# A four-layer graph network on one core: node blocks centred by TensorE, equality masks by transfer, and new engine orders in the first attention stage

## The edit

In the lane, the host lays the node blocks of this stage out turned (`xT`), in groups of 128 rows by two nodes of 64 features, and TensorE multiplies them by the centring matrix into PSUM. The two VectorE operations that summed and subtracted are gone; ScalarE squares, and VectorE scales, out of the one PSUM tile `pXT`, into which the turned result also goes. The mask that raises the running maximum at a new target was made by ScalarE from `same`; it is now made once in the first stage as bfloat16, written to DRAM, and read back by a transfer that spreads one row over 128 partitions, two per step. The edge tile `N1` has a column of ones beside each 128 columns, so that one multiplication of 129 columns does what one of 128 and one of a single column did. The order of work on TensorE, ScalarE, VectorE and the DMA queue is new: the halves are interleaved one by one, and the lane's work goes with r rather than with q.

```diff
+        k.gate = k.dram("gate", (EP + CE,), BF16)
...
+                sp.wait_ge(gated, 2)
+                sp.dma_start(k.gate[0:EP].rearrange("(q e) -> q e", e=2 * P), gate[:, :]).then_inc(gate_out, 16)
+                sp.dma_start(row(k.gate[EP:EP + CE], CE), gate_end[:, :]).then_inc(gate_out, 16)
...
+                v.tensor_scalar(gate[:, :], k.sameq[:, :], BIG, -BIG, ALU.mult, ALU.add).then_inc(gated, 1)
+                v.memset(gate_end[:, :], -BIG).then_inc(gated, 1)
...
+def after(eng, sem, value):
+
+    if not isinstance(value, int) or value > 0:
+        eng.wait_ge(sem, value)
...
+class TurnedLane:
+
+
+    def __init__(self, nc, g, k, xT, count):
+        self.nc, self.k, self.xT, self.count = nc, k, xT, count
+        F = NODE_ROWS * C
+        self.XT = [[g.sb(f"nx{w}{b}", [P, F]) for b in range(2)] for w in range(2)]
+        self.Z = [g.sb(f"nz{b}", [P, NODE_ROWS // 2 * (P + 1)]) for b in range(2)]
+        self.Q = [g.sb(f"nq{b}", [P, F]) for b in range(2)]
+        self.ZT = [g.sb(f"nzt{b}", [P, F]) for b in range(2)]
+        self.st = [g.sb(f"nst{b}", [P, 2, NODE_ROWS]) for b in range(2)]
+        self.pXT = g.ps("pXT", [P, F])
+        self.x_in = [g.pair(f"x_in{w}_") for w in range(2)]
+        self.x1_out, self.turned_out = g.pair("x1_out"), g.pair("turned_out")
+        self.d = {n: g.sem("d_" + n) for n in ("cen", "sq", "sumsq", "ln", "dev", "norm", "gram", "turned", "flat")}
+
...
+    def sp_load(self, sp, i, w):
+        for b in range(2):
+            if not isinstance(i, int) or i >= 2:
+                sp.wait_ge(self.d["cen"], 2 * i + (b - 3))
+            sp.dma_start(self.XT[w][b][:, :], one_block(self.xT, 2 * i + b)).then_inc(self.x_in[w][b], 16)
+
+    def sp_store(self, sp, i, b):
+        sp.wait_ge(self.d["norm"], last_of(i, b))
+        sp.dma_start(groups(node_rows(self.k.x1, 2 * i + b, P), NODE_ROWS // 2), self.twos(b))\
+            .then_inc(self.x1_out[b], 16)
+
...
+    def pe_center(self, pe, i, w, b):
+        pe.wait_ge(self.x_in[w][b], 8 * i + (8 if w else 16))
+        after(pe, self.d["flat"], 2 * i + b)
+        for n in range(NODE_ROWS // 2):
+            s = self.nc.tensor.matmul(self.pXT[:, n * P:n * P + P], self.XT[w][b][:, n * P:n * P + P],
+                                      self.k.center[:, :], start=True, stop=True)
+        s.then_inc(self.d["cen"], 1)
+
+    def act_square(self, act, i, b):
+        d = self.d
+        act.wait_ge(d["cen"], last_of(i, b))
+        after(act, d["sumsq"], 2 * i + (b - 1))
+        self.nc.scalar.activation(self.Q[b][:, :], self.pXT[:, :], ACT.Square).then_inc(d["sq"], 1)
+
+    def dve_sumsq(self, dve, i, b):
+        d = self.d
+        dve.wait_ge(d["sq"], last_of(i, b))
+        after(dve, d["dev"], 2 * i + (b - 1))
+        self.nc.vector.tensor_reduce(out=self.st[b][:, 0, :], in_=groups(self.Q[b][:, :], NODE_ROWS),
+                                     op=ALU.add, axis=AX).then_inc(d["sumsq"], 1)
+
+    def act_dev(self, act, i, b):
+        s, d, st = self.nc.scalar, self.d, self.st[b]
+        act.wait_ge(d["sumsq"], last_of(i, b))
+        s.activation(st[:, 0, :], st[:, 0, :], ACT.Ln, scale=1.0 / C, bias=self.k.eps[:, 0:1]).then_inc(d["ln"], 1)
+        act.wait_ge(d["ln"], last_of(i, b))
+        after(act, d["norm"], 2 * i + (b - 1))
+        s.activation(st[:, 1, :], st[:, 0, :], ACT.Exp, scale=-0.5).then_inc(d["dev"], 1)
+
+    def dve_norm(self, dve, i, b):
+        d = self.d
+        dve.wait_ge(d["dev"], last_of(i, b))
+        if not isinstance(i, int) or i >= 1:
+            dve.wait_ge(d["gram"], 2 * i + (b - 1))
+            dve.wait_ge(self.x1_out[b], 16 * i)
+        self.nc.vector.tensor_tensor(
+            self.twos(b).rearrange("p n (h f) -> p n h f", h=2),
+            self.pXT[:, :].rearrange("p (n h f) -> p n h f", h=2, f=C),
+            self.st[b][:, 1, :].rearrange("p (n h) -> p n h", h=2).unsqueeze(3)
+            .to_broadcast([P, NODE_ROWS // 2, 2, C]), ALU.mult).then_inc(d["norm"], 1)
+
+    def pe_turn(self, pe, i, b):
+        d = self.d
+        pe.wait_ge(d["norm"], last_of(i, b))
+        for n in range(NODE_ROWS // 2):
+            s = self.nc.tensor.transpose(self.pXT[:, n * P:n * P + P], self.Z[b][:, n * (P + 1):n * (P + 1) + P],
+                                         self.k.ident[:, :])
+        s.then_inc(d["turned"], 1)
+
+    def pe_gram(self, pe, i, b, pG):
+        pe.wait_ge(self.d["norm"], last_of(i, b))
+        for n in range(NODE_ROWS // 2):
+            rows = self.Z[b][:, n * (P + 1):(n + 1) * (P + 1)]
+            s = self.nc.tensor.matmul(pG, rows[:, 0:P], rows, start=False, stop=False, skip_group_check=True)
+        s.then_inc(self.d["gram"], 1)
+
...
-        lane = NodeLane(nc, g, k, a["x"], 0, ITERS)
+        lane = TurnedLane(nc, g, k, a["xT"], ITERS)
...
+                def gates(q, w):
+                    for b in range(2):
+                        if again(q):
+                            sp.wait_ge(e["maxed"], 2 * q + (b - 3))
+                        sp.dma_start(anew[w][b][:, :], row(k.gate[bass.ds((2 * q + b) * CE + 1, CE)], CE)
+                                     .to_broadcast([P, CE])).then_inc(gate_in[w][b], 16)
+
+                def sources(r, b):
+                    sp.wait_ge(e["norm"], last_of(r, b))
+                    for n in range(2):
+                        sp.dma_start(one(by_chunk(k.t1), 2 * r + (b + 2 * ITERS))[:, 2 * n:2 * n + 2, :],
+                                     groups(N1[b][:, n * (P + 1):n * (P + 1) + P], 2)).then_inc(s1_out[b], 16)
+
+                def targets(r, b):
+                    sp.wait_ge(e["znorm"], last_of(r, b))
+                    sp.dma_start(one(by_chunk(k.d1), 2 * r + b), groups(Z[b][:, :], CT)).then_inc(d1_out[b], 16)
+
+                def step(q, r, w, more=True):
+                    if q is not None and more:
+                        gates(q + 1, 1 - w)
+                        lane.sp_load(sp, q + 1, 1 - w)
                     if r is not None:
                         for b in range(2):
-                            sp.wait_ge(e["znorm"], last_of(r, b))
-                            sp.dma_start(one(by_chunk(k.d1), 2 * r + b), groups(Z[b][:, :], CT)).then_inc(d1_out[b], 16)
-
-                def step(q, r, w, more=True):
-                    if q is not None and more:
-                        lane.sp_load(sp, q + 1, 1 - w)
-                    if r is not None:
-                        lane.sp_store(sp, r)
-                    edges(q, r)
-                    if r is not None:
-                        lane.sp_store_turned(sp, r)
-
+                            lane.sp_store(sp, r, b)
+                            sources(r, b)
+                            if b == 0:
+                                lane.sp_store_turned(sp, r, 0)
+                        for b in range(2):
+                            targets(r, b)
+                        lane.sp_store_turned(sp, r, 1)
+
+                gates(0, 0)
...
+                def moments(r, b):
+                    pe.wait_ge(e["norm"], last_of(r, b))
+                    for n in range(CT // 2, CT):
+                        m = N1[b][:, n * (P + 1):(n + 1) * (P + 1)]
+                        i = t.matmul(pG[:, 0, :], m[:, 0:P], m, start=False, stop=False, skip_group_check=True)
+                    i.then_inc(e["gram"], 1)
 
                 def step(q, r, w):
                     if q is not None:
-                        for b in range(2):
-                            pe.wait_ge(got[w][b], seen(q, w, 32 * CT))
-                            if q >= 2:
-                                pe.wait_ge(e["ratio"], 2 * q - 2)
-                            elif q == 1:
-                                pe.wait_ge(e["sq"], last_of(0, b))
-                            for n in range(CT):
-                                i = t.transpose(pA[b][:, n * P:n * P + P], W[q % RING][b][:, n * P:n * P + P], k.ident[:, :])
-                            i.then_inc(e["turned"], 1)
-                        z = k.z[:, q * CE:(q + 1) * CE]
-                        rows = low, high
-                        for b in range(2):
-                            pe.wait_ge(e["ends"], last_of(q, b))
-                            reuse(pe, e["diffs"], 2 * q)
-                            t.matmul(pL[b][:, :], k.w_logit[:, :], XF[b][:, :], start=True, stop=False,
-                                     skip_group_check=True)
-                        for b in range(2):
-                            for n in range(CT):
-                                i = t.matmul(pA[b][:, n * P:n * P + P], XF[b][:, n * P:n * P + P], k.center[:, :],
-                                             start=True, stop=True)
-                            i.then_inc(e["shown"], 1)
-                        for b in range(2):
-                            reuse(pe, e["weighed"], 2 * q)
-                            t.matmul(pV[b][:, :], k.w_value[:, :], XF[b][:, :], start=True, stop=False,
```

(176 more changed lines are left out.)

280 lines of the change are left out of this document (149 added, 131 removed).

## The computation

```python
x = _layernorm(x + L0(src, dst, x, edge_attr))
# L0:
d = gelu(layer_norm(gelu(layer_norm(coords @ Wd1 + bd1)) @ Wd2 + bd2))
logits = (x @ W1)[target] - (x @ W2)[source] + d
e = exp(logits - segment_max(logits, target)[target])
a = e / segment_sum(e, target)[target]
out = segment_sum(a * ((x @ W3)[source] + d), target)
# then a mean aggregation with batch norm, a scalar attention and three graph
# convolutions with a softmax; each ends in x = _layernorm(x + ...)
```

## Baseline

| | before |
|---|---|
| time, median of 3 runs | 3082.28 us |
| span of the profiled execution | 3092.1 us |
| TensorE busy | 2467.6 us (80%) |
| VectorE busy | 2304.0 us (75%) |
| ScalarE busy | 1817.8 us (59%) |
| GpSimd busy | 1864.4 us (60%) |
| instructions | 54755 |

### Its profile

The page is one execution under the profiler, slowest core; times in us unless marked ns, Lnnn a source line. Parts: engine busy times, 40 slices in busy tenths (PEclk is TensorE's granted clock), DMA queues, the critical chain, the costliest instruction groups (busy, mean ns, idle before and its releaser), DMA issues. The chain is left out here.

```text
span 3092.1 us, 54755 instructions
## 1 busy us (share of the span) xinstructions
PE 2467.6 (80%) x14217; PEld 1678.4 (54%) x14217; DVE 2304.0 (75%) x4327; ACT 1817.8 (59%) x4100; POOL 1864.4 (60%) x1959
## 2 busy tenths in 40 slices
PE   3986787776777799699957599997999799987662
PEld 1554555555666677455525466665666566643331
DVE  5568999998677588678877567774444488899995
ACT  2896777776222388577741256662333477777773
POOL 4756777700777300188851377775777687836666
PEclk9998888888799888798877889997999799999995
DMA  3343445433687688533324756554555334323331
GB/s 93 83 120 94 119 130 133 127 94 100 178 231 228 162 180 179 123 110 103 99 60 107 176 143 169 168 155 135 146 144 144 98 109 119 111 84 90 98 89 34
DMA packets 745066, 391.68 MB, mean 127 GB/s; under 512 B 518724, under 2 KB 650799, under 8 KB 744944
## 3 DMA queue, kind: packets, MB, share of 16 engines
q1 hardware_dynamic: 693756, 332.28, 39.4%
q0 software_dynamic: 51200, 58.03, 7.6%
HBM read 215.54 MB, written 175.61 MB: 126 GB/s over the span
## 5 line engine op out<-in xcount | busy, mean ns | idle before, releaser
L1373 POOL DMA_INDIRECT g_W<-t,g_cols x400 | 459.9, 1150 | 132.2 <-issue 101.3
L467 POOL DMA_INDIRECT fr_W<-in_x,fr_idx x400 | 416.7, 1042 | 153.4 <-issue 109.1
L1373 POOL DMA_INDIRECT ou_W<-t,ou_cols x200 | 224.9, 1124 | 58.6 <-issue 47.4
L3201 POOL DMA_INDIRECT out<-ou_F,ou_ways x200 | 208.7, 1043 | 75.7 <-issue 51.2
L3628 POOL DMA_INDIRECT de_V<-t,de_cols x200 | 217.0, 1085 | 53.3 <-issue 40.9
L1373 POOL DMA_INDIRECT me_W<-t,me_cols x200 | 199.9, 999 | 58.1 <-issue 47.7
L1080 PE MATMUL at_pL<-at_XF,w_logit 128*128 128x512 f32 x100 | 92.4, 1078 | 98.4 <-ACT at_XF L1135 98.4
L1363 POOL COPY de_cols<-pos 128x8 int32 (+1 forms) x25 | 7.3, 293 | 260.1 <-POOLq L88 260.0
L3135 DVE TENSOR_TENSOR g_Z<-g_pD,dinv 128x256 f32<-128x256 f32 x50 | 21.2, 425 | 136.4 <-PE g_pD L3054 132.7
L954 ACT ACTIVATE me_nzt<-me_pXT 128x512 f32<-128x512 f32 x47 | 28.1, 597 | 151.3 <-PE me_pXT L937 111.4
L1595 PE MATMUL ou_pH<-ou_H,w 128*128 128x512 f32 x188 | 103.3, 675 | 14.1 <-ACT ou_H L1589 11.1
(11 more groups left out here) (644 smaller groups left out, 8331.7 us busy)
## 6 DMA issues: line engine op xcount, KB each, us to landing
mg_y<-wanted SPq DMA_DIRECT2D x50, 256.0 KB
at_nx<-in_x SPq DMA_DIRECT2D x50, 256.0 KB
x<-at_nz SPq DMA_DIRECT2D x50, 256.0 KB
x1T<-at_nzt SPq DMA_DIRECT2D x50, 256.0 KB, 2.5
t<-up_X SPq DMA_DIRECT2D x100, 128.0 KB
t<-g_HS SPq DMA_DIRECT2D x50, 256.0 KB
t<-g_HD SPq DMA_DIRECT2D x50, 256.0 KB
g_D<-t SPq DMA_DIRECT2D x50, 256.0 KB
```

Source lines behind the costliest of these rows:

```text
L467: self.nc.gpsimd.indirect_dma_start(out=self.W[w][b][:, (2 * t + h) * C:(2 * t + h + 1) * C], out_offset=None, in_=self.table, in_offset=b ...
L1373: nc.gpsimd.indirect_dma_start(out=slot(w, b, t), out_offset=None, in_=table, in_offset=bass.IndirectOffsetOnAxis(ap=cols[w][:, c:c + 1], ...
L3201: nc.gpsimd.indirect_dma_start(out=out, out_offset=bass.IndirectOffsetOnAxis(ap=ways[w][:, c:c + 1], axis=0), in_=F[w][b][:, t * C:(t + 1) ...
```

## On the chip

Run time went down by 2.7%.

The kernel took 3011.06 us (median of 4 runs, 3003.04 to 3013.81) against 3084.37 us before (4 runs, 3074.97 to 3088.06). The ratio of the runs compared is 0.9727 with a 95% interval of 0.9689 to 0.9765: 2.7% faster, 84 us by the ratio and 73 us by the medians. The medians lie inside the forecast's range; the ratio applied to the 3082.28 us of before gives 2998 us, just under it. A forecast of 3027 us, a gain of some 57 us, was too small. One of the ten executions of the kernel before with the masks by transfer took 7884.59 us, at a mean granted clock of 0.435, and is left out of all numbers.

What follows compares the result with a forecast made beforehand. VectorE bounds the first attention before, TensorE after: 18.0 us a step saves 2.4 us in about 24 steps, 57 us; pipeline filling and mask write cost about 2 us. Forecast 3027 us, between 3003 and 3062.

Steps and rivals of the forecast that it cites:

- The limit before: First attention stage, kernel before: VectorE binds, busy 96.6 of 100 us, 19.7 us of a 20.38 us step.
- VectorE's new work: First attention stage: sum and subtraction leave both node blocks, 2.7 us a step less, leaving VectorE 17.0 us.
- TensorE's new work: First attention stage: centring adds 2.9 us a step, single-column products save 1.1 us; TensorE at 18.0 us becomes busiest.
- part of it comes back: TensorE in the first attention: some added work returns if its wait for ScalarE, 40.3 us in ten steps, shrinks; unsized.
- The new orders cannot reach the bound in full: First attention stage: node blocks pass serially through one PSUM tile, twice a step, so the busiest engine's bound is missed.
- The strongest way to a slower kernel: Serial pass through the PSUM tile sets a 21.5 us step, costing 28 us, ending at 3110 us; chance of slower 0.04.

Runs made afterwards that it cites:

- The same filling: Changed kernel with 15 useless TensorE products in the edge stage's 4.0 us gap: 3013.98 us; with the running maxima also in one tile: 3012.20 us.

## Looking back

### Why the gain was right in kind and too small in size

**The limit before: right.** The forecast said that VectorE bounds the stage of the first attention. With four of its operations made small, the changed kernel's step fell from 17.07 to 15.88 us, and VectorE went from 98.9 to 94.6 us busy of 100 while TensorE went to 98. VectorE set the step to that point. Before the change it was not quite alone: it waited 0.4 us of 20.49 in each step for TensorE's slow products.

**VectorE's new work: right.** The forecast took 2.7 us off VectorE's 19.7 us a step and had 17.0 us left; the trace shows 16.9 of a step of 17.1 us. Putting the centring back on VectorE, with all the rest of the change kept, made the step 19.59 us and the stage 513.5 us, against 17.07 and 452.1. So the centring by TensorE is the main cause of the gain: 61.4 of the 83.7 us that the stage lost (535.8 to 452.1 us).

**TensorE's new work: the step that failed.** The forecast gave TensorE 16.2 us of old work, 2.9 us for the new centring and 1.1 us less for the products with a single column: 18.0 us, above VectorE's 17.0, and took 18.0 us as the likeliest step. The measured step is 17.07 us with TensorE 16.0 us busy, less than VectorE's 16.9, so VectorE and not TensorE set the step. The sum carried a half-speed clock over into the new kernel. Before, TensorE waited 4.0 us in each step (40.3 us in ten) for ScalarE's copy, the granted clock was 0.83 over the stage, and the products right behind the wait filled 3.78 us (logits) and 2.95 us (centring) of a step; afterwards they fill 2.10 and 1.95 us at a granted clock of 1.00. That is 2.7 us a step in the old 16.2 us that a half-speed clock had put there. The new centring, priced by the slow rows at 2.9 us, is 2.1 us a step (16 instructions; 184 of them take 24.3 us). These two, 2.7 and 0.8 us, would bring the forecast's 18.0 us down to 14.5 us; 16.0 us were measured. Of the 1.5 us between them 0.4 us is longer times of the other groups, and some 1.0 us is that the groups overlap less in the record: added up from 500 to 602.4 us they take 19.1 us a step before, with 16.3 us busy, and 17.8 us after, with 16.0 us busy. Why they overlap less was not found out. That the wait was the cause was shown on the kernel before: with three useless products put into the wait and nothing else changed, the mean of a logits product fell from 1101 to 618 ns and that of a centring product from 361 to 275 ns, the granted clock rose to 1.00, and the step took 19.90 instead of 20.49 us. The forecast did name this return ("part of it comes back"), but kept it out of its number. Its caution about TensorE was sound in part: with the edges centred twice, 16 more products a step on TensorE alone, the step grew from 17.07 to 17.79 us. But TensorE was busy for 95.8 of 100 us and not full; VectorE waited 0.8 us a step for ScalarE, which waited 1.3 us for TensorE.

**"The new orders cannot reach the bound in full": wrong here.** The forecast took steps to lose time to the serial pass of the node blocks through a single PSUM tile, though its 18.0 us is the bare bound of TensorE and holds no such loss. VectorE idles 0.2 us of 17.1 in the new orders. The two blocks together hold the tile for 15.0 us of a step, so the pass fits, with 2.1 us to spare. The strongest way to a slower kernel, a serial pass of 21.5 us, did not occur.

**What the rest of the change brought.** With the centring taken back out, 22.3 us of the stage's gain remained (535.8 to 513.5 us), 0.90 us a step, which the forecast did not count. The clock's return belongs to this part and not to the centring: with VectorE centring again the granted clock was still 0.97 and a logits product took 612 ns. In the old orders its return alone is worth 11.4 us, as the filled wait on the kernel before shows (535.8 to 524.4 us). The masks by transfer are worth 9.0 us in the new orders (461.1 us with ScalarE's copies back) and nothing in the old ones (536.0 us). Joining the product of ones to its neighbour brought nothing (452.8 us without it). The clock's 11.4 us and the masks' 9.0 us come from different orders, so they do not add up to the 22.3 us for certain, and what the orders are worth by themselves was not measured.

**The sum.** 20.49 - 17.07 = 3.42 us a step, over 24 steps 82 us, against 83.7 us in the stage and 84 us by the ratio of times. The forecast's 2.4 us a step fell short by 0.93 us for the step taken as 18.0 and by 0.11 us for the old step, read from a single pair of scans as 20.38.

**Differences that the change did not make.** The edge stage ended 12 us later and the code behind the attention stage ran 19 us shorter in the first trace after. Running the changed kernel again gave 239.4 us for the first (249.8 before it, 237.7 in the kernel before) and 2306.5 us for the second (2299.4 and 2318.6), and thirteen traces of all the kernels scatter over 236.0 to 254.6 and 2299.4 to 2327.3 us. Only the attention stage's time repeats (452.1 and 452.7 us).

### What to carry to other kernels

Before a duration goes into a sum for TensorE, look at the granted clock of the stretch it was read in and at the wait ahead of it: if the change removes that wait, price old and new products by rows at the clock that will hold then. Compare the new work of every engine with the new work of the limit, not with the old step; here 0.4 us a step more on TensorE was free (17.06 us), while 16 more products, 1.0 us more of its busy time, cost 0.7 us a step though it was not full. So look, too, at who waits for the engine that gets the work. A copy or a mask off the path costs nothing under one order of instructions and 9 us under a tighter one, so its worth is measured in the orders that will ship.

### What the hardware showed that was not expected

- Useless products made a kernel faster: with three in TensorE's wait of 4.0 us, the stage took 11.4 us less, at a ratio of 0.9968 (0.9939 to 0.9997).
- The share of idle time did not tell the clock. The kernel before, TensorE busy for 79.7 of 100 us with one wait of about 4 us a step, had a granted clock of 0.83; the kernel with the new orders and VectorE centring, busy for 77.3 of 100 us with waits of 2.1 us at the longest, had 0.97.
- After an idle stretch of 4.0 us in the edge stage the granted clock came back near 95 us in one execution and near 120 us in another of the same kernel, though TensorE's record showed no idle time from 90 us on in either. Its stage ended at 239.4 and at 249.8 us.
- The same filling kept the clock at 1.00 in one trace and let it fall to 0.50 in another, where the products stood at the same place and took as long.
- A VectorE copy of one column recorded with 143 ns held up the scan behind it by 60 ns; taking two such copies off a step gave 0.16 us.
